# AdaLN-LoRA and FFN kernel: four units of W side by side at the head, last down steps bank by bank

**Profile.** The page is one execution under the profiler, slowest core; times in us unless marked ns, Lnnn a source line. Parts: engine busy times, 40 slices in busy tenths (PEclk is TensorE's granted clock), DMA queues, the critical chain, the costliest instruction groups (busy, mean ns, idle before and its releaser), DMA issues.

```text
span 1468.0 us, 16990 instructions
## 1 busy us (share of the span) xinstructions
PE 1450.3 (99%) x6454; PEld 1201.6 (82%) x6454; DVE 1111.2 (76%) x1333; ACT 537.1 (37%) x789; POOL 1.4 (0%) x6
## 2 busy tenths in 40 slices
PE   6999999999999999999999999999999999999998
PEld 5888888888888888888888888888888888888886
DVE  2678999888888557799988888887888964455542
ACT  3435333333333344353333333332333343434321
POOL 0000000000000000000000000000000000000000
PEclk8999999999999999999999999999999999999999
DMA  6721222222222447302322222233574553335553
GB/s 176 204 83 33 79 79 95 86 93 94 94 93 94 160 150 221 101 1 87 106 94 88 79 81 84 93 130 109 186 250 146 173 172 95 100 94 160 177 185 115
DMA packets 74945, 174.00 MB, mean 119 GB/s; under 512 B 8464, under 2 KB 9488, under 8 KB 73840
## 3 DMA queue, kind: packets, MB, share of 16 engines
q1 hardware_dynamic: 50672, 125.20, 27.9%
q10 hardware_dynamic: 24192, 47.72, 8.9%
HBM read 124.13 MB, written 48.76 MB: 118 GB/s over the span
## 4 chain that ended last, share of the span: by engine, by line
PE 97%; DMA 1%; SPq 1%; ACT 0%; issue 0%; DVE 0%; DVEq 0%
PE ps L1543 19%; PE ps L1544 19%; PE ps L1545 19%; PE ps L1669 10%; PE ps L1670 10%; PE ps L1668 10%; PE ps L1515 4%; PE ps L1516 4%; PE ps L1517 4%; DMA t2f<-loraB 1%; SPq L463 1%; PE ps L1522 0%; PE ps L1506 0%; PE ps L1507 0%; ACT Wr L611 0%
## 5 line engine op out<-in xcount | busy, mean ns | idle before, releaser
L1543 PE MATMUL ps<-T,Wr 128*128 128x512 f32 x1208 | 469.9, 389 | 0.0
L1544 PE MATMUL ps<-T,Wr 128*128 128x512 f32 x1208 | 469.9, 389 | 0.0
L1545 PE MATMUL ps<-T,Wr 128*128 128x512 f32 x1208 | 469.9, 389 | 0.0
L1545 PEld LDWEIGHTS ps<-T,Wr 128*128 128x128 f32 x1208 | 226.8, 188 | 47.1
L1543 PEld LDWEIGHTS ps<-T,Wr 128*128 128x128 f32 x1208 | 226.8, 188 | 46.9
L1544 PEld LDWEIGHTS ps<-T,Wr 128*128 128x128 f32 x1208 | 226.8, 188 | 46.9
L611 ACT ACTIVATE Wr<-buf 128x1024 fp32r<-128x1024 f32 (+1 forms) x157 | 159.3, 1020 | 221.8 <-PE ps L1545 170.0
L1668 PE MATMUL ps<-Wr,T 128*128 128x512 f32 x616 | 239.6, 389 | 0.0
L1669 PE MATMUL ps<-Wr,T 128*128 128x512 f32 x616 | 239.6, 389 | 0.0
L1670 PE MATMUL ps<-Wr,T 128*128 128x512 f32 x616 | 239.6, 389 | 0.0
L981 DVE TENSOR_TENSOR Wr<-land,Wr 128x512 fp32r<-128x512 f32 x154 | 106.0, 690 | 144.2 <-ACT Wr L611 144.0
(11 more groups left out here) (106 smaller groups left out, 1207.2 us busy)
## 6 DMA issues: line engine op xcount, KB each, us to landing
land<-hsp SPq DMA_DIRECT2D x154, 256.0 KB, 2.8
raw<-guq SPq DMA_DIRECT2D x44, 512.0 KB, 4.0
hsp<-t2f ACTq DMA_DIRECT2D x88, 256.0 KB, 3.1
hsp<-zz ACTq DMA_DIRECT2D x66, 256.0 KB, 2.7
sz<-gusz SPq DMA_DIRECT2D x44, 256.0 KB, 4.4
zz<-wT SPq DMA_DIRECT2D x18, 512.0 KB, 5.4
outgo<-xT SPq DMA_DIRECT2D x8, 1024.0 KB, 5.1
outT<-outgo ACTq DMA_DIRECT2D x14, 512.0 KB, 3.8
```

The source lines that it names most:

```text
L1543: pe.matmul(o, wh, th, start=(first and k == 0), stop=False, skip_group_check=True)
L1544: pe.matmul(o, wh, tl, start=False, stop=False, skip_group_check=True)
L1545: i = pe.matmul(o, wl, th, start=False, stop=(k == MB - 1), skip_group_check=True)
```

**Old kernel.**

- time before, median of 3 runs: 1469.83 us (1469.45 to 1471.25)
- profiled execution: its own time, its span: 1469.82 us, 1468.0 us
- TensorE busy (PE): 1450.3 us, 99%
- VectorE (DVE), ScalarE (ACT) busy: 1111.2 us, 537.1 us
- all waits of PE in 0 to 60 us: 5.7 us (L1522, for lh), 5.1 us (L1506, for A), 1.3 us (start), 0.3 us
- granted clock in 10-15, 15-20, 20-25, 30-35, 35-40, 40-50 us: 0.85, 0.50, 0.97, 0.90, 0.50, 0.96
- DVE busy in 41-62, 62-83, 83-104 us: 11.72, 18.89, 14.06 us of 21

**Task.**

```python
base_out = einsum('bti,oi->bto', x, W) + b
lora_h   = einsum('bti,bir->btr', x, lora_As[adapter_mapping])      # rank 16
lora_out = einsum('btr,bro->bto', lora_h, lora_Bs[adapter_mapping])
c = base_out + lora_out * 2.0
# dequantize(): two 4-bit codes of a word, minus zero, times scale, by groups of 64
h = silu(c @ Wg.T) * (c @ Wu.T)                                     # inter = 2752
out = x + h @ Wd.T
```

**Change tried.** In the first block of the first half, units 0 to 3 are computed side by side: W comes in four slices of 256 columns for all four units at once (`load_slices`, `round_slices`, `low_slices`), and for each chunk of x TensorE does units 1, 2, 0, 3, with `lora_in` one chunk behind. Units 0, 1, 2, 3 lie in ring slots 0, 1, 2, 4. Unit 4 follows before `lora_out` of all five; the raw unit loads, x chunks of block 1 and their splits are placed anew. In the last three down steps the loops are exchanged: bank by bank, the three steps inside; each bank is evicted after its own last matmul, the last one in two halves, which SyncE and ScalarE store.

```diff
@@ -44,6 +44,17 @@
 
 RING = 5
 UNIT_SLOTS = 3
+
+AHEAD_SLOTS = (0, 1, 2, 4)
+AHEAD = len(AHEAD_SLOTS)
+SLICE = D // AHEAD
+
+NEXT_UNIT = ({2: 6, 4: 7, 6: 8, 7: 9}, {m: m + 2 for m in range(KT)})
+
+AHEAD_END = (1, 2, 0, 3)
+AFTER_BANKS = (4, 0)
+
+NEXT_CHUNK = ({1: 1, 3: 2, 5: 3}, {2: 0, 3: 1, 4: 2, 5: 3})
 OP_SLOT = (3, 1, 2, 0, 4)
 
 OPS = 7
@@ -74,6 +85,7 @@
 LAND = 5
 T_AHEAD = 3
 T_EARLY = 4
+BANKWISE = 3
 W_AHEAD = 5
 W_EARLY = 5
 
@@ -136,6 +148,12 @@
 
 def unit(h, n, m):
     return h * HALF_UNITS + n * KT + m
+
+
+def cond_bank(h, u):
+    if h == 0 and AHEAD <= u < AHEAD + len(AFTER_BANKS):
+        return AFTER_BANKS[u - AHEAD]
+    return COND_BANKS[u % 4]
 
 
 def place(j, i):
@@ -224,7 +242,7 @@
         h_out = [sem(f"h_out{i}") for i in range(4)]
         t_out = [sem(f"t_out{i}") for i in range(4)]
         o_out = [sem(f"o_out{i}") for i in range(2)]
-        end_out = [sem(f"end_out{i}") for i in range(4)]
+        end_out = [sem(f"end_out{i}") for i in range(5)]
 
         zeroed = sem("zeroed")
         set_loaded = sem("set_loaded")
@@ -249,7 +267,8 @@
         joined, hf_done, evicted = sem("joined"), sem("hf_done"), sem("evicted")
 
         lora_mm, c_mm, p_mm = sem("lora_mm"), sem("c_mm"), sem("p_mm")
-        k_mm = sem("k_mm")
+        end_mm = sem("end_mm")
+        k_mm, ahead_mm = sem("k_mm"), sem("ahead_mm")
 
         block = ctx.enter_context(nc.Block())
 
@@ -299,8 +318,17 @@
             per_half = len(range(w_stage(u), HALF_UNITS, 3)) if u > 1 else 1
             return (h * per_half + (u - 2) // 3 + 1 if u > 1 else h + 1) * 16
 
-        def unit_slot(u):
-            return u % UNIT_SLOTS
+        def unit_slot(h, u):
+            return AHEAD_SLOTS[u] if h == 0 and u < AHEAD else u % UNIT_SLOTS
+
+        def slices(part, c):
+
+            q0 = part * D + c * SLICE
+            return Wr[:, 0:AHEAD - 1, q0:q0 + SLICE], Wr[:, AHEAD_SLOTS[-1], q0:q0 + SLICE]
+
+        def raw_slices(c):
+            a = w_raw(c).rearrange("p (u q) -> p u q", u=AHEAD)
+            return a[:, 0:AHEAD - 1, :], a[:, AHEAD - 1, :]
 
         def ring(s, part, q0, q1):
             return Wr[:, s, part * D + q0:part * D + q1]
@@ -396,6 +424,12 @@
             def load_w(h, u):
                 sp.dma_start(w_raw(u), wT[TILES[u // KT][u % KT], :, :]).then_inc(w_in[w_stage(u)], 16)
 
+            def load_slices(c):
+
+                sp.dma_start(w_raw(c).rearrange("p (u q) -> p u q", u=AHEAD),
+                             wT[0:AHEAD, :, c * SLICE:(c + 1) * SLICE].rearrange("u p q -> p u q"))\
+                    .then_inc(w_in[w_stage(c)], 16)
+
             def load_a(h, n):
                 for b in range(2):
                     sp.dma_start(araw[:, b, :], loraA[ds(adapters[h][n * 2 + b], 1), :, :]
@@ -455,29 +489,33 @@
 
             sp.dma_start(bcol[:, :], bias).then_inc(bias_in, 16)
             load_x(0, 0, 0)
-            load_w(0, 0)
+            load_slices(0)
             adapters = [None, None]
             for h in range(HALVES):
                 if h == 0:
                     load_x(h, 0, 1)
+                    load_slices(1)
                     adapters[0] = [sp.value_load(idx[0:1, b:b + 1], min_val=0, max_val=SLOTS - 1) for b in range(4)]
                     load_a(h, 0)
                     load_x(h, 0, 2)
+                    load_slices(2)
                     load_x(h, 0, 3)
-                    load_w(h, 1)
-                    load_w(h, 2)
+                    load_slices(3)
+                    load_w(h, 4)
+                    sp.wait_ge(u_lo, 3)
+                    load_w(h, 5)
                     load_b(h, 0)
                 else:
                     sp.wait_ge(joined, HALVES * PAIRS * 2 + 2)
                     sp.wait_ge(hf_done, event(0, PAIRS, 3))
-                load_w(h, 3)
-                load_w(h, 4)
-                if h > 0:
+                    load_w(h, 3)
+                    load_w(h, 4)
                     inner_stored(0, KP)
                     sp.wait_ge(h_sum, KP * 4)
                 load_x(h, 1, 0)
-                sp.wait_ge(u_lo, unit(h, 0, 2) + 1)
-                load_w(h, 5)
+                if h > 0:
+                    sp.wait_ge(u_lo, unit(h, 0, 2) + 1)
+                    load_w(h, 5)
                 load_x(h, 1, 1)
                 if h > 0:
                     sp.wait_ge(b_lo, h * 2 * 2 + 2)
@@ -486,10 +524,10 @@
                 load_w(h, 6)
                 sp.wait_ge(a_lo, h * 2 + 1)
                 load_a(h, 1)
+                sp.wait_ge(u_lo, unit(h, 0, 4) + 1)
+                load_w(h, 7)
                 sp.wait_ge(x_lo, h * 8 + 5)
                 load_x(h, 1, 2)
-                sp.wait_ge(u_lo, unit(h, 0, 4) + 1)
-                load_w(h, 7)
                 load_gate_up(1, 1)
                 sp.wait_ge(x_lo, h * 8 + 6)
                 load_x(h, 1, 3)
@@ -588,10 +626,11 @@
             load_residual(7)
             (mh, n), h = outcome(7)
             for m in range(4):
+                cols = slice(0, NT) if m < 3 else slice(0, BT)
                 sp.wait_ge(evicted, 7 * 4 + m + 1)
                 q = (mh * 4 + m) * NT
-                sp.dma_start(out[h * 2 + n, :, q:q + NT], outgo[:, m, :]).then_inc(end_out[m], 16)
-            for m in range(4):
+                sp.dma_start(out[h * 2 + n, :, q:q + NT][:, cols], outgo[:, m, cols]).then_inc(end_out[m], 16)
+            for m in range(5):
                 sp.wait_ge(end_out[m], 16)
 
 
@@ -615,13 +654,21 @@
                 act.wait_ge(x_in[t], (h * of + before + 1) * 16)
                 copy(x_part(n, c)[0], x_raw(n, c), x_hi)
 
+            def round_slices(c):
+                act.wait_ge(w_in[w_stage(c)], 16)
+                (some, one), (raw_some, raw_one) = slices(0, c), raw_slices(c)
+                act.activation(some, raw_some, ACT.Copy)
+                copy(one, raw_one, u_hi)
+
             def round_unit(h, u):
                 act.wait_ge(w_in[w_stage(u)], w_landed(h, u))
-                if u >= UNIT_SLOTS:
+                if h == 0 and u < AHEAD + len(AFTER_BANKS):
+                    act.wait_ge(ahead_mm, AHEAD_END.index(u % UNIT_SLOTS) + 1)
+                elif u >= UNIT_SLOTS:
                     act.wait_ge(c_mm, h * HALF_UNITS + u - UNIT_SLOTS + 1)
-                elif h > 0:
+                else:
                     act.wait_ge(p_mm, last(h - 1, ("P5", "P3", "P2")[u]))
-                copy(ring(unit_slot(u), 0, 0, D), w_raw(u), u_hi)
+                copy(ring(unit_slot(h, u), 0, 0, D), w_raw(u), u_hi)
 
             def round_a(h, n):
                 if n > 0 or h > 0:
@@ -650,7 +697,7 @@
                 m = TILES[n][i]
                 act.wait_ge(c_mm, unit(h, n, i) + 1)
                 s = (B11, B21)[m // MB] if n == 0 else B22
-                act.activation(t_part(s, 0, (m % MB) * NT, (m % MB + 1) * NT), ps[:, COND_BANKS[i % 4], :],
+                act.activation(t_part(s, 0, (m % MB) * NT, (m % MB + 1) * NT), ps[:, cond_bank(h, n * KT + i), :],
                                ACT.Identity, bias=bcol[:, m:m + 1]).then_inc(c_hi, 1)
 
             def keep_c12(h, i):
@@ -829,22 +876,25 @@
                     act.dma_start(out[h * 2 + n, :, q:q + 2 * NT],
                                   outgo[:, 2 * i:2 * i + 2, :].rearrange("p m n -> p (m n)")).then_inc(o_out[i], 16)
 
-            round_x(0, 0, 0)
-            round_unit(0, 0)
-            round_x(0, 0, 1)
-            round_a(0, 0)
-            round_x(0, 0, 2)
-            round_x(0, 0, 3)
-            round_unit(0, 1)
-            round_b(0, 0)
+            for c in range(AHEAD):
+                round_x(0, 0, c)
+                round_slices(c)
+                if c == 1:
+                    round_a(0, 0)
             for h in range(HALVES):
                 evac_lora(h, 0)
+                if h == 0:
+                    round_unit(0, AHEAD)
+                    round_b(0, 0)
+                    round_unit(0, AHEAD + 1)
+                    round_x(0, 1, 0)
                 act.wait_ge(bias_in, 16)
                 for m in range(KT):
-                    round_unit(h, m + 2)
+                    if m in NEXT_UNIT[h]:
+                        round_unit(h, NEXT_UNIT[h][m])
                     evac(h, 0, m)
-                    if m in (2, 3, 4, 5):
-                        round_x(h, 1, m - 2)
+                    if m in NEXT_CHUNK[h]:
+                        round_x(h, 1, NEXT_CHUNK[h][m])
                     if m == 5:
                         round_a(h, 1)
                     if m == 6:
@@ -974,6 +1024,11 @@
                 if kp == 5 and evicts_in(run) is not None:
                     store_out(evicts_in(run))
 
+            (mh, n), h = outcome(7)
+            act.wait_ge(evicted, 8 * 4 + 1)
+            q = (mh * 4 + 3) * NT + BT
+            act.dma_start(out[h * 2 + n, :, q:q + BT], outgo[:, 3, BT:NT]).then_inc(end_out[4], 16)
+
 
         @block.vector
         def _(dve):
@@ -985,9 +1040,15 @@
                 high, rest = x_part(n, c)
```

(154 more changed lines are left out.)

**After the run.** Faster: a run takes 0.58% less time than it did.

| | before | changed kernel |
|---|---|---|
| time, median of 5 runs | 1470.03 us (1469.45 to 1472.04) | 1461.97 us (1459.99 to 1463.56) |
| ratio | | 0.9942, 95% interval 0.9928 to 0.9956 |
| profiled execution: own time, span | 1469.82, 1468.0 us | 1459.99, 1458.2 us |
| start of the last `lora_out` of unit 7 | 73.64 us | 60.05 us |
| start of the first gate/up product | 123.30 us | 115.66 us |

The kernel is faster, but by less than the range of the prediction (1452.5 to 1460.5 us) held. The profiled execution is the quickest of the five, so stretches are taken from the traces and totals from the medians.

The account below looks back on a forecast made before the run. The prediction took TensorE to bound the kernel nearly everywhere, busy 99% of the span. Head gain 15.6 - 1 - 1 - 1.5 = 12.1 us, tail 2.0 us: 1469.8 - 12.1 - 2.0 = 1455.7 us, range 1452.5 to 1460.5 us.

Parts of the forecast that it names:

- The head loses 15.6 us: Head, 8.94 to 41.01 us: 32.1 us pass with 16.4 us of matmul work; 15.6 us are lost, 10.8 us as waits.
- 1 us at the third chunk: Head: the third chunk is split near 22 us against 21 us for TensorE, which leaves 1 us of waiting.
- 1 us for slower slices and the clock: Head: allowance of 1 us for slices of W that land slower and a dip of the clock.
- The four reads of an adapter index: Head: index reads stand ahead of the third chunk's issue, so it can't land earlier; split expected near 22 us.
- B of block 0, issued near 23 us: Head: B took 16.2 us to land; issued near 23 us it is split by about 40 us, covered by unit 4 until 41 us.
- 1.5 us for VectorE being late with unit 8: Before unit 8: allowance of 1.5 us, as VectorE has less slack there, 18.9 us busy of 21 us.
- The end gives 2.0 us: Behind the last matmul: bank-by-bank evictions hide three of four, the last takes about 0.8 us; gain with smaller last store 2 us.
- The strongest way to a slower kernel: Head: slices land at half rate, 4 us wait per chunk at clock 0.50, VectorE late; about 1474 us; slower had chance 0.02.

**Why the prediction was wrong: the gain came, and 6.9 us of it went at unit 8.**

The measured gain is 8.1 us against a forecast of 14.1 us. **The main cause: the head became about 13.6 us shorter, but W of unit 8, the first unit of the next block, was issued only 8.2 us earlier, stood behind two slow loads of adapter B, and took 14.5 us to land.** TensorE waited 4.37 us for it and then ran at granted clock 0.50 for a while, at 0.43 us a matmul instead of 0.23 us; of 13.59 us of lead at the end of unit 7, 7.64 us were left at the first gate/up product. With this one load issued ahead of B the kernel took 1455.41 us instead of 1462.35 us; with B read from plain tiles, the order untouched, it took 1454.95 us.

That is 6.9 us between medians. The quickest run of the changed kernel (1459.99 us) lost 5.95 us between the end of unit 7 and the first product; in a second trace of it (1461.42 us) the lower clock lasted longer and the loss was 7.74 us.

Point by point:

- *The head loses 15.6 us, and four units side by side win it back but for 1 us at the third chunk and 1 us for slower slices and the clock.* Right in sum. The first matmul on data stood at 9.32 us against 8.94 us and the third chunk was waited for 1.29 us, 1.7 us of the 2 us allowed; the clock didn't dip, it stayed at its full level of 2.4 GHz (granted clock 1.00) up to 60 us. The lead of 13.59 us at the end of unit 7 is what these terms give (15.6 - 1 - 1 = 13.6 us).
- *The four reads of an adapter index stand ahead of the third chunk's loads in SyncE's queue, so it can't be ready before 22 us.* Right: TensorE started it at 22.70 us.
- *B of block 0, issued near 23 us, is split by 40 us under cover of unit 4.* Right: its loads were issued from 23.01 us on, VectorE's rests ended at 40.86 us (38.51 + 2.35 us), and `lora_out` of the five units began at 41.99 us without a wait.
- *1.5 us for VectorE being late with unit 8.* This is the step that failed. The place was right, the resource and the size were not. What TensorE lacked at unit 8 was the raw tile itself: VectorE sat idle for 3.78 us before it could split it. VectorE's own lateness is 0.9 us, seen once the load was moved; the sum had no term for the landing of that load. The term should have been about 6 to 8 us: 4.37 us of waiting and 1.6 us at the lower clock in one trace, 4.75 and 3.0 us in the other. With the load moved ahead of B the stretch from the last `lora_out` of unit 7 to the first product was only 1.2 us longer than in the kernel before (50.83 against 49.66 us), so 1.5 us would have been near for VectorE alone.
- *The end gives 2.0 us.* Right: with the end alone changed the kernel took 1468.35 us against 1470.32 us (95% interval of the ratio 0.9974 to 0.9992).
- *The strongest way to a slower kernel: short rows of the slices at half the rate.* Did not come: chunks 0 and 1 ran without a gap from 9.32 us to the third chunk. The 1474 us given for this case came without a sum.

Why did the load's issue not move as far as TensorE? SyncE issues in program order, and the last x chunk ahead of B waits for VectorE's rest of an earlier chunk. Before the change that chunk's split stood behind the evictions of units 0 to 3, which came one by one as TensorE ended each unit, the last at 51.99 us. Now it stands behind those of units 0 and 1 alone, but these can't start before `lora_out` at 41.99 us. VectorE's timeline before (first two lines) and changed:

```profile
51.99 0.75 DVE L1016 SCALAR_TENSOR_TENSOR T<-ps,bcol,T 128x512 fp32r<-128x512 f32 x1 [2.39 <-ACT T L653]
52.94 1.23 DVE L981 TENSOR_TENSOR T<-zz,T 128x1024 fp32r<-128x1024 f32 x1 [0.20 <-ACT T L611]
...
43.21 1.41 DVE L1077 SCALAR_TENSOR_TENSOR T<-ps,bcol,T 128x512 fp32r<-128x512 f32 x2
44.73 1.23 DVE L1036 TENSOR_TENSOR T<-zz,T 128x1024 fp32r<-128x1024 f32 x1
```

The x chunk was issued at 45.98 us instead of 54.19 us, and B and W of unit 8 followed at once in both kernels. In the kernel before, the same W landed at 70.2 us (56.08 + 14.1 us), its rest was ready at 72.5 us, and TensorE wanted it at 73.87 us: 1.4 us of slack that no row of TensorE's waits showed, because TensorE didn't wait. The slack, the issue and the landing together give the new wait: 13.6 - 8.2 + 0.4 - 1.4 = 4.4 us.

W of unit 8 landed 14.5 us after its issue behind B and 6.4 us after its issue ahead of it. The Trainium skill, *DMA: Bandwidth & Descriptors*, section "Queues, rings and completion order", says that on each DMA engine descriptors are consumed in ring order. By that rule a load moved ahead of B lands sooner, and the runs agree.

**What to carry to other kernels.**

When a change takes a wait out of the tensor engine, go down its later operands and compare, for each, the time at which its load is issued and lands with the time at which it will now be wanted: a load keeps its slack only if its issue moves as far as its consumer. A list of waits without an entry says nothing on how close the next load is; the distance from landing to first use, less the work that lies between (here a copy and a subtraction, 2.3 us), does. Put the load of the next tile ahead of slow loads that are wanted later.

**What the runs showed of the hardware.**

Loads of 16 rows of B repeated eight times were far slower than plain loads of the same bytes: in the 8 us behind the issue of unit 8's W 220 GB/s were moved with them in the queue and 372 GB/s without them, at a DMA share of 1.00 and 0.98. It was so with B of block 0 too: in the kernel before 168 GB/s were moved from 25 to 30 us, at a share of 0.99. B also differs from the plain tiles in that its address comes from a register. The loads of A take theirs from a register too and landed in as little as 1.8 us, but no run read plain rows of B by way of a register, so that part isn't set apart.

With unit 8's load moved ahead, from 57 to 61 us while B was still under way, the DMA share was 0.53:

```profile
57.00:61.00 4.00, 3.50 (x17) 2.75 (x15) 3.93 (x5) 0.00 (x0) 0.00 (x0) 1.00 0.53 148
```

The Trainium skill, *DMA: Bandwidth & Descriptors*, section "Rules for kernel authors", says that a leading dimension of c copies confines a transfer to at most c of the 16 engines; B's source leads with eight copies. The share of 0.53 agrees with that, and with B read from plain tiles the share fell from 1.01 (54 to 55 us) to 0.09 (56 to 57 us) without such a stretch. It can't be all: at a share of 1.00 all 16 engines were busy and still moved only 220 GB/s. No run had B's dimensions in another order, so how much of the slowness it makes stays open.

The waits of 1.29 us (changed kernel) and 0.9 us (unit 8's load moved) left the granted clock at 1.00, while those of 5.08 and 5.67 us in the kernel before and of 4.37 and 4.75 us in the two traces of the changed kernel were each followed by matmuls 0.43 us apart. Nearly the same wait was dearer in one run of the changed kernel than in the other, as the lower clock lasted longer: 1.6 us against 3.0 us lost behind it.
